# First half's state-space stage interleaved with cross-attention, in a PSUM bank of its own

### What is the reference?

```python
x = x + xattn(layernorm(x), ctx)      # 16 heads, one shared k and v of width 32, then @ w_concat
x = x + ssm(layernorm(x))             # below
x = x + ffn(layernorm(x))             # 2 of 32 prototypes per token, low rank

def ssm(x):
    gate, value_raw, params = split(x @ W_in.T)               # 1024, 1024, 64 channels
    value = silu(dw_bias + causal_conv4(value_raw))
    dt = clip(softplus(params[..., 0] + dt_bias), 1e-4, 0.1)
    kd = 0.5 * sigmoid(params[..., 1])
    bc = normalise(value @ W_bc.T)                            # Bz, Bx, Cz, Cx of 32 heads, 32 states
    y = scan over 64 time steps of (z, s) with dt, kd, A, Bz, Bx; y_t = Cz.z + Cx.s
    return ((y + skip * value) * silu(gate)) @ W_out.T
```

### What does the change do?

The concat products, their residuals and moments, the first half's layer norm, parameters, value products and convolution, the spreads of the coefficients and 34 of the recurrence's first 64 steps are done inside the attention loop, at fixed places (batch, key tile). They use PSUM bank 7, which the scores give up: the scores for the maxima go bank by bank through three banks (4 to 6), and each maximum reads one bank of 401 columns where it read two. The second half's layer norm comes between the bc products of group 0, and its parameters are computed separately, on VectorE in groups 0 and 1. The group products start right behind the attention.

```diff
-ITEMS = UNITS + 1
+ITEMS = 2 * UNITS + 1
+PVB, SIDE, EB = 2, 3, 7
+CAT_AT = ((3, 4), (5, 4), (7, 4), (9, 4))
+CATBANK = (EB, EB, EB, EB, 4, 5, 6, 4)
+LN_AT = ((4, 4), (6, 4), (8, 4), (10, 4))
+VAL_AT = ((11, 5), (11, 9), (12, 1), (12, 4), (14, 2), (14, 5), (14, 8), (14, 11))
+PARAM_AT, DT_AT, DAMP_AT = (12, 8), (13, 4), (13, 8)
+SPREAD_AT = ((14, 1), (14, 3), (14, 4), (14, 6))
+SILU_AT, SPREAD1_AT, SCALE_AT = (15, 1), ((15, 7), (15, 8)), (15, 9)
+STEPS_AT = {(14, 8): 1, (14, 9): 1, (14, 10): 2, (14, 11): 3, (14, 12): 3}
+STEPS_AT.update({(15, k): 2 for k in range(1, 13)})
+REST = 12
...
-            def unit_banks(b, n):
-                wait(pe, s_itemfree, ITEMS * b + n - 1)
-                return 4 + 2 * ((ITEMS * b + n) % 2)
+            def item_bank(b, n):
+                wait(pe, s_itemfree, ITEMS * b + n - 2)
+                return 4 + n % 3
...
             def unit_max(b, n):
-                dve.wait_ge(s_item, ITEMS * b + n + 1)
-                o = 4 + 2 * ((ITEMS * b + n) % 2)
-                V.tensor_reduce(mxp[:, n // 2, n % 2:n % 2 + 1], ps[:, o:o + 2, 0:KB], AX.XY, ALU.max).then_inc(s_itemfree, 1)
+                for e in range(2):
+                    item = 2 * n + e
+                    dve.wait_ge(s_item, ITEMS * b + item + 1)
+                    V.tensor_reduce(mxp[:, n // 2, 2 * (n % 2) + e:2 * (n % 2) + e + 1], ps[:, 4 + item % 3, 0:KB], AX.X,
+                                    ALU.max).then_inc(s_itemfree, 1)
...
@@ in the attention loop of TensorE
+                    if (b, kt) in CAT_AT:
+                        cat(CAT_AT.index((b, kt)))
+                    if (b, kt) in LN_AT:
+                        ln_turn(LN_AT.index((b, kt)))
+                    if (b, kt) == PARAM_AT:
+                        params(0)
+                    if (b, kt) == DT_AT:
+                        dt_turn(0)
+                    if (b, kt) in VAL_AT:
+                        value_early(VAL_AT.index((b, kt)))
+                    if (b, kt) in SPREAD_AT:
+                        spread(0, SPREAD_AT.index((b, kt)))
+                    if (b, kt) == SILU_AT:
+                        for t in (4, 5, 6):
+                            cat(t)
+                    if (b, kt) in SPREAD1_AT:
+                        for m in range(2):
+                            spread(1, 2 * SPREAD1_AT.index((b, kt)) + m)
...
@@ in the attention loop of VectorE
+                    for i, (lb, lk) in enumerate(LN_AT):
+                        if (b, kt) == (lb, lk - 3):
+                            ln_normal(i)
+                        if (b, kt) == (lb, lk + 2):
+                            ln_lo(i)
+                    for t, (cb, ck) in enumerate(CAT_AT):
+                        if (b, kt) == (cb, ck + 1):
+                            residual_1(t)
+                    part = 13 * b + kt - 13 * PARAM_AT[0] - PARAM_AT[1] - 3
+                    if 0 <= part < 9:
+                        params(0, part)
+                    if 12 <= part < 15:
+                        params(0, part - 3)
+                    for v, (vb, vk) in enumerate(VAL_AT):
+                        if 13 * b + kt == 13 * vb + vk + 2:
+                            conv_early(v)
+                    if b == SILU_AT[0] and 0 <= kt - SILU_AT[1] - 3 < VC:
+                        value_lo(kt - SILU_AT[1] - 3)
+                    if b == B - 1 and 3 <= kt < 6:
+                        residual_1(kt + 1)
+                    if (b, kt) == (B - 2, 7):
+                        start(0)
+                    if (b, kt) in STEPS_AT:
+                        advance(STEPS_AT[b, kt])
...
@@ behind the attention, VectorE
+            ln_late = halves_of(3, early_h, early_l)
+            ln_late[0](0)
+            ln_late[0](1)
+            advance(REST)
+            residual_1(7)
+            for i in range(2):
+                ln_late[1](i)
+                ln_late[0](i + 2)
+            advance(2 * TH - done[0])
+            for i in range(2, 4):
+                ln_late[1](i)
...
@@ groups, TensorE
+                    if hf == 0 and g == 0:
+                        bc(0, 0)
+                        cat(7)
+                        bc(0, 1)
+                        pe.wait_ge(s_bcc, 8)
+                        layer_norm(3, range(2))
+                        bc(0, 2)
+                        layer_norm(3, range(2, 4))
+                        bc(0, 3)
+                        values(0)
+                        ss(0)
+                        params(1)
+                        continue
...
@@ groups, VectorE
                 for g in range(NG):
                     vectors(g)
+                    if hf == 0 and g == 0:
+                        for part in range(9):
+                            params(1, part)
+                    if hf == 0 and g == 1:
+                        for part in range(9, 12):
+                            params(1, part)
+                        dve.wait_ge(s_grow, 2)
+                    if hf == 0 and g == 2:
+                        dve.wait_ge(s_dtc, 2)
                     chunk(g)
```

More of the change, by code:

```diff
@@ L185, in build, with param_rows @@
         d = carve(2 * HT).rearrange("p (j t) -> p j t", j=2)
+        assert cursor[0] <= wp_at
+        cursor[0] = wp_at
+        dtt = carve(256).rearrange("p (b h) -> p b h", b=4)
+        ut = [carve(512).rearrange("p (b i) -> p b i", b=4) for _ in range(2)]
+        assert cursor[0] <= late_at
+        cursor[0] = late_at
+        t2 = carve(2 * HT).rearrange("p (j t) -> p j t", j=2)
+        pd = carve(2 * HT, F16).rearrange("p (f j t) -> p f j t", f=2, j=2)
+        coef = carve(2 * TH * NS).rearrange("p (j t s) -> p j t s", j=2, t=TH)
+        growth = carve(2 * HT).rearrange("p (f t) -> p f t", f=2)
+        rc = carve(HT)
         xn_b = t2
         gtmp = bt
-        prod = kk[0:64, 0:HT + HB]
-        prod_inv = d[0:64, 0, :]
-        cursor[0] = 0
+        def param_rows(a):
+            rows = arena[:, a + HT + HB:a + 5 * HT + HB].rearrange("p (j t) -> p j t", j=4)
+            return rows, arena[:, a:a + HT + HB]
+        cp, prod = zip(param_rows(0), param_rows(psi1_at + 2 * plane - 5 * HT - HB))
+        cursor[0] = xb_at
         xn_c = carve(2 * D).rearrange("p (u d) -> p u d", u=2)
@@ L474, in bank, with layer_norm @@
                 return ps[:, b, :]
-            def layer_norm(k):
+            def layer_norm(k, tiles=range(4)):
                 var, stdd, xnr, tr, hi, lo = ln_sems[k]
                 xn, banks = LN[k]
-                for i in range(4):
+                for i in tiles:
                     pe.wait_ge(xnr, i + 1)
@@ L586, in pv, with cat @@
                 last.then_inc(s_pv, 1)
+            def cat(t):
+                if t == 0:
+                    weights_there(pe, 1)
+                if t < 4:
+                    early_free(pe, ("cat", t))
+                elif t == 4:
+                    pe.wait_ge(s_itemfree, ITEMS * B)
+                elif t == 7:
+                    pe.wait_ge(s_x1, 5)
+                pe.wait_ge(s_oh, 2 * t + 2)
+                pe.wait_ge(s_ol, 2 * t + 2)
+                w_hi, w_lo = (w[:, 1, :].rearrange("p (c n) -> p c n", c=DC) for w in (wh, wl))
+                k = 0
+                for a, b in ((oth, w_hi), (oth, w_lo), (otl, w_hi)):
+                    for c in range(DC):
+                        last = mm(bank(CATBANK[t]), a[:, c, t * P:(t + 1) * P], b[:, c, :], start=(k == 0), stop=(k == 3 * DC - 1))
+                        k += 1
+                last.then_inc(s_y, 1)
@@ new lines, in ln_turn, with wide @@
+            def ln_turn(i):
+                pe.wait_ge(ln_sems[2][2], i + 1)
+                early_free(pe, ("ln", i))
+                for c in range(DC):
+                    last = nc.tensor.transpose(bank(EB)[:, c * P:(c + 1) * P], xn_b[:, i % 2, c * P:(c + 1) * P], ident[:, :])
+                last.then_inc(ln_sems[2][3], 1)
+            def wide(half, n, v, dst, done):
+                s = chunk_at(half, n + v // 4)
+                if v % 4 == 0:
+                    weights_there(pe, s)
+                hi = wh[:, slot(s), :].rearrange("p (c n) -> p c n", c=DC)
+                lo = wl[:, slot(s), :].rearrange("p (c n) -> p c n", c=DC)
+                cols = slice((v % 4) * P, (v % 4 + 1) * P)
+                k = 0
+                for a, b in ((hi, xbh), (hi, xbl), (lo, xbh)):
+                    for c in range(DC):
+                        last = mm(dst, a[:, c, cols], b[:, c, :], start=(k == 0), stop=(k == 3 * DC - 1))
+                        k += 1
+                last.then_inc(done, 1)
@@ new lines, in value_early, with params @@
+            def value_early(v):
+                if v == 0:
+                    pe.wait_ge(ln_sems[2][4], 4)
+                    pe.wait_ge(ln_sems[2][5], 4)
+                early_free(pe, ("val", v))
+                wide(0, 0, v, bank(EB), s_vp)
+            def params(hf):
+                pe.wait_ge(ln_sems[2 + hf][4], 4)
+                pe.wait_ge(ln_sems[2 + hf][5], 4)
```

(148 more changed lines are left out.)

438 lines of the change are left out of this document (228 added, 210 removed).

### Where does the old version spend its time?

One profiled execution on the slowest core, in us unless ns is written; L12 is line 12 of the kernel. 1 busy time (PEld: TensorE's weight loads), 2 busy tenths in 40 slices (PEclk: granted clock), 3 DMA queues, 4 the chain that ended last, 5 costly groups with the idle time before them and its releaser, 6 DMA issues.

```text
span 1518.7 us, 27105 instructions
## 1 busy us (share of the span) xinstructions
PE 1319.6 (87%) x11458; PEld 618.6 (41%) x11458; DVE 1015.0 (67%) x1666; ACT 619.5 (41%) x1080; POOL 222.8 (15%) x166
## 2 busy tenths in 40 slices
PE   4799999999999998936759999975989999997778
PEld 3243344344444443312325554543434554553343
DVE  7766677777776776368668887776636778454642
ACT  5255555556555555364313323323334333322220
POOL 5575455454300000000000000000000000000000
PEclk8799999999999999967869998996999999998889
DMA  6868656555423200000213334330213433332101
GB/s 266 306 248 314 232 198 223 205 215 205 171 88 114 90 1 2 28 1 28 83 49 104 113 99 121 95 118 28 76 64 119 122 102 111 114 115 66 66 9 47
DMA packets 52056, 180.52 MB, mean 119 GB/s; under 512 B 6432, under 2 KB 6816, under 8 KB 49888
## 3 DMA queue, kind: packets, MB, share of 16 engines
q1 hardware_dynamic: 50928, 178.58, 34.0%
q10 hardware_dynamic: 1008, 0.23, 0.1%
HBM read 147.32 MB, written 31.46 MB: 118 GB/s over the span
## 4 chain that ended last, share of the span: by engine, by line
PE 68%; DVE 22%; ACT 4%; DMA 4%; issue 3%; SPq 0%; DVEq 0%; ACTq 0%
PE ps L743 17%; PE ps L583 12%; PE ps L523 6%; PE ps L570 6%; PE ps L554 6%; PE ps L782 3%; PE ps L666 3%; PE ps L872 3%; DMA arena<-norm_rows 2%; DVE arena L1495 2%; DVE arena L1498 2%; DVE arena L1303 1%; PE ps L936 1%; DVE arena L1333 1%; PE ps L649 1%
## 5 line engine op out<-in xcount | busy, mean ns | idle before, releaser
L1333 DVE TENSOR_REDUCE arena<-ps 128x1 f32<-128x802 f32 x256 | 248.4, 989 | 143.6 <-PE ps L554 142.2
L1041 ACT ACTIVATE arena<-ps 128x512 f32<-128x512 f32 (+1 forms) x416 | 228.5, 596 | 162.4 <-PE ps L570 160.5
L743 PE MATMUL ps<-arena,wh 128*128 128x512 f16 x1024 | 257.6, 410 | 10.5 <-ACT arena L1127 10.5
L743 PEld LDWEIGHTS ps<-arena,wh 128*128 128x128 f16 x1024 | 104.8, 104 | 146.6 <-issue 35.3
L570 PE MATMUL ps<-arena 104*128 104x512 f16 (+1 forms) x416 | 156.7, 388 | 0.3 <-ACT arena L1041 0.3
L554 PE MATMUL ps<-arena 96*128 96x401 f16 x512 | 133.2, 344 | 5.4 <-issue 2.9
L583 PE MATMUL ps<-arena 128*32 128x256 f32 (+1 forms) x1664 | 133.9, 393 | 3.9 <-DVE arena L1352 3.9
L583 PE MATMUL ps<-arena,ones 128*32 128x256 f32 (+1 forms) x1664 | 129.4, 383 | 0.0
L743 PE MATMUL ps<-arena,wl 128*128 128x512 f16 x512 | 120.9, 379 | 0.0
L463 POOL TENSOR_TENSOR wl<-wst,wh 128x1024 f16<-128x1024 f32 x50 | 107.0, 2140 | 4.2
L523 PE MATMUL ps<-arena 128*64 128x400 f32 (+1 forms) x512 | 104.1, 554 | 1.7 <-DVE arena L1315 1.6
(11 more groups left out here) (231 smaller groups left out, 1693.6 us busy)
## 6 DMA issues: line engine op xcount, KB each, us to landing
arena<-in_ctx SPq DMA_DIRECT2D x16, 3202.0 KB, 11.9
wst<-in_w SPq DMA_DIRECT2D x52, 512.0 KB, 7.2
wh<-w SPq DMA_DIRECT2D x46, 512.0 KB, 3.6
wl<-w SPq DMA_DIRECT2D x46, 512.0 KB, 4.5
arena<-norm_rows SPq DMA_DIRECT2D x64, 256.0 KB, 5.0
w<-wh SPq DMA_DIRECT2D x48, 256.0 KB, 4.8
w<-wl SPq DMA_DIRECT2D x48, 256.0 KB, 5.9
norm_rows<-arena SPq DMA_DIRECT2D x16, 256.0 KB, 2.0
```

Of the source, the lines that this page charges most:

```text
L743: last = mm(bank(j), a[:, c, j % 2, :], b[:, c, :], start=(k == 0), stop=(k == 3 * VC - 1))
L1041: f(pr[k % 2][0:nk, 512 * q:512 * q + 512], ps[0:nk, n % 2, :], ACT.Exp, scale=SC).then_inc(s_exp, 1)
L1333: V.tensor_reduce(mxp[:, n // 2, n % 2:n % 2 + 1], ps[:, o:o + 2, 0:KB], AX.XY, ALU.max).then_inc(s_itemfree, 1)
```

### How fast was the old version?

| what | us |
|---|---|
| median of 3 runs (1511.83 to 1521.27) | 1520.94 |
| the profiled execution | 1520.4 |
| its span | 1518.7 |
| TensorE (PE) busy | 1319.6 (87%) |
| VectorE (DVE) busy | 1015.0 (67%) |
| ScalarE (ACT) busy | 619.5 (41%) |

### What happened to the run time?

The kernel now needs 3.0% more time.

| | before | after |
|---|---|---|
| median, us | 1519.49 (1511.83 to 1521.27, 4 runs) | 1564.9 (1563.05 to 1567.59, 4 runs) |
| ratio | | 1.0304, 95% interval 1.0267 to 1.0342 |
| span of the profiled execution | 1518.7 | 1560.2 |
| PE / DVE / ACT busy | 1319.6 / 1015.0 / 619.5 | 1358.0 / 1042.6 / 624.6 |

The account below looks back on a forecast made before the run. TensorE was taken to bound the attention until about 620 us, then a serial preparation chain of 173 us. 173 - 50 - 50 - 15 - 14 = 44 us saved gave 1477 us, range 1450 to 1508.

Parts of the forecast that it names:

- 15 us of stalls: In the attention, TensorE waits from three banks in flight and in-order waits, above all in batches 12 to 15: 15 us.
- The average room of VectorE: In the attention VectorE was busy 359 of 500 us, so it was taken to have room on average.
- The stretch behind the attention: From the attention to the first group's first vector work: 173 us before, about 50 us left after the change.
- The second half's separate parameters: Run a second time in the groups, where VectorE is on the chain: 11.3 and some 3 us more, 14 lost.
- The work moved into the attention: About 50 us of TensorE work, all lengthening the attention: concat tiles 18, value tiles 21, the rest an estimated 11.
- A maximum of 401 columns: On VectorE in the attention, one single-bank maximum should take about 570 ns.
- The way to a slower kernel that was named: Attention waits for VectorE, stalls 75 us instead of 15, about 1537 us; slower by over 1% had chance 0.07.
- 40 us of dearer maxima: In the attention, two single-bank maxima cost VectorE 0.15 us more than one of 802 columns, 40 us over 256.
- the moved conversions: Conversions moved into the attention, named with the 40 us of maxima as what could make VectorE the limit; no size given.

### Why was the prediction wrong?

**The main cause.** The change takes the fourth PSUM bank away from the scores whose row maxima are found. The kernel before with this alone, maxima by single banks in three banks and nothing moved, took 1568.02 us against 1520.09, 48 us more; with four single banks it took 1517.22. The changed kernel takes 1564.9, 45 us more than before where 44 less were forecast. So the lost bank by itself costs as much as the whole change loses. The work that the change moves was to gain 59 us without the stalls (44 + 15); against the kernel with three banks alone it gained 3, as about 60 us of further idle time and half clock came with it.

**How it costs.** At the end of each of the first batches VectorE shifts the maxima and converts q, and in batches 5 to 9 of the changed kernel builds constants, before it takes the next maximum. With three banks TensorE then waits at that point, near the end of the batch, 1.8 to 3.3 us with three banks alone and 1.8 to 6.2 in the changed kernel, which in the stretch of 118 to 600 us waits 43.1 us in all for maxima, where the kernel before waits for none. After such a wait it works on at half clock: 0.50 from 327.3 to 340.9 us around the wait of batch 5. Over the whole attention the changed kernel has 57 us more of idle TensorE and some 37 more through the clock. Altering only the order, so that TensorE makes one unit of scores (two products) ahead and the constants come early in the batch, took 34 us back in the changed kernel (1530.72). In the kernel with three banks alone one unit ahead took back only 13 of the 48 (1555.19), though the waits of the matmuls for maxima fell from 21.2 to 1.4 us. So the order at the end of the batch is worth most of what the changed kernel loses, but only the smaller part of what three banks cost by themselves. By which waits the other 35 us come about is not shown.

**The step that failed: 15 us of stalls.** The prediction saw three banks and in-order waits, and put 15 us on them, "above all in batches 12 to 15", an amount that it worked out from no row. Measured, it is 57 us of idle time and 37 of clock. In batches 12 to 15 the added idle time is 18.7 us (22.6 against 3.9), near the 15; the other 38 lie in batches 1 to 11, 27 of them in batches 5 to 9. Three things were missed. The waits come in the early batches too, where little was moved yet: the kernel with three banks alone has them in batches 1 to 9. The average room of VectorE (359 of 500 us busy) says nothing of a point where it has 3 to 6 us of other work in a row; there the number of free banks decides. And each wait was priced at its own length, without the half clock behind it.

**The terms that held.** The stretch behind the attention was put at 50 us from 173, and measured 48.8 from 172.9. The second half's separate parameters were put at 14 us: the two groups that do them are 10.2 and 3.4 us longer from one vector start to the next, 13.6 in all. The work moved into the attention was put at 50 us, of which 11 were an estimate without rows, and is busy 54.5 by its own lines: the concat tiles 21.4 (put at 18), the value tiles 23.4 (21), the rest 9.7 (11). A maximum of 401 columns was put at 570 ns and took 567.

**The way to a slower kernel that was named** had VectorE as the limit, by 40 us of dearer maxima and the moved conversions, and 1537 us. The direction is right, the reason only in part. The dearer maxima made VectorE 16 us busier in the attention, not 40, and with four banks they cost no time (1517.22). With three banks in the changed kernel, cutting each maximum from 567 to 224 ns (which leaves a part of the computation out) brought 1516.21, while TensorE still waited 28.6 us for maxima in 118 to 600 us. Taken together this speaks for VectorE's time mattering because the banks are few; shorter maxima with four banks, which would show it, were not run.

**Where the rest of the gain went.** Against the kernel with three banks alone the moved work gains 3 us only (1564.9 against 1568.02); with one unit of scores ahead in both instead of two, 24 (1530.72, with the constants early in the batch, against 1555.19). Behind the attention it does save 124 us. But the attention is 105 us longer than with three banks alone (655.7 against 550.6), and of these about 60 are again idle time (41: 72.3 - 31.2) and clock (some 19: 52 - 33). Of the 41, 20 fall in batches 5 to 9 (32.4 against 12.4), where the constants now stand ahead of the q conversions, and 18 in batches 10 to 15 (26.8 against 8.4), which hold most of the moved work. How much the change would gain with four banks for the maxima was not tried, since all eight banks are in use.

### What carries over to other kernels?

A buffer taken from a producer that is busy 97% of the time (TensorE in this attention) was not paid for by the average room of its consumer. Look in the timeline for the longest run of other work that the consumer does between two releases, and ask whether the buffers left bridge it. That run is not the whole price: here, moved out of the way in the kernel with three banks alone, it left 35 of the 48 us. So before anything is moved, run the kernel with the fewer buffers alone. And price a wait of TensorE in a dense stretch at more than its length: read what clock was granted behind the waits that are already there.

### What did the runs show of the hardware?

The granted clock fell behind single waits of a few us. In the kernel with three banks alone a wait of 2.59 us in batch 6 was followed by 3.4 us at 0.50, between stretches at 1.00; in the changed kernel it fell during a wait of 6.21 us and stayed at 0.50 up to 340.9 us. The length of the wait did not decide it alone: with three banks and one unit ahead a wait of 1.16 us that ended at 233.2 us left the clock at 1.00 from there to 250 us, and one of 1.16 us that ended at 309.4 us was followed by 0.51 from 311.4 to 314.8. Batch 11 of the changed kernel, with 0.9 us idle in all (39.10 - 38.17), kept 1.00 throughout:

```profile
560.40:599.50 39.10, 38.17 (x338) 15.17 (x336) 27.85 (x52) 20.39 (x38) 0.00 (x0) 1.00 0.22 85
```

The Trainium skill, page "TensorE: Matmul & The Clock Gate", section "A second HAM failure mode: psum-queue depth-cycling", tells of a kernel in which cycling through PSUM banks left TensorE briefly idle between groups of matmuls, often enough that its clock swung between the two levels. This case's trace agrees: with three banks alone TensorE waited 1.8 to 3.3 us for a bank at the end of each of batches 1 to 9, and during or behind each of these waits the clock fell to 0.50, for 3.4 to 10.2 us.

A copy on VectorE that took 0.42 us in batch 3 took 2.25 in batch 5, and lengthened the wait there. GpSimd's subtraction of the weight split ran at that time; it ended at 327.77 us (324.81 + 2.96), and the copy at 328.05. In batches 6 and 7 the same copy took 2.33 and 2.23 us, each time with this subtraction running; so the work ahead of the next maximum is some 1.8 us longer in each of the batches 5 to 7 than a free copy would make it. The changed kernel's copy in batch 3, and GpSimd's instruction in batch 5:

```profile
237.75 0.42 DVE L1502 COPY arena<-arena 32x1024 f16<-32x1024 f16 x1
```

```profile
324.81 2.96 POOL L537 TENSOR_TENSOR wl<-wst,wh 128x1024 f16<-128x1024 f32 x1
```

The Trainium skill, page "SBUF — State Buffer", section "SBUF: two separate sides", says that GpSimd shares a pair of SBUF ports with VectorE's instructions in a two-port mode or with two SBUF inputs, and that the instruction that starts first holds the pair to its end while the other waits. The ends of the two, 0.28 us apart, fit that; which mode the copy takes is not in the trace, and no run here takes GpSimd's work away.
